# Attention of the second and third layer groups: one computation of the scores per head, exponentials with a bias per row, their transposes by TensorE

## The chip, the cores and the metric

The kernel runs on one NeuronCore of a Trainium2 chip. It is one launch. The metric is the device time of that launch in microseconds (us), taken as the median of several executions. A comparison of two kernels here can tell a difference of about 2% from none.

## What is computed

A decoder of twelve layers in four groups L0 to L3, each of attention, cross attention and a feed-forward part, over `x` of 8 samples x 256 tokens x 256 features and a context of 8 x 120 x 256, all in float32. Behind every layer stands `x = layernorm(x + layer(x))`. Three of the twelve layers are the subject here: L2a (causal attention), L2x (cross attention over 120 context tokens with one mask for all heads) and L3a (rotary attention without a mask). Each has 16 heads whose queries and keys are 16 wide; the values are 64 wide in L2a, 16 wide in the others.

```python
# L2a
q = (x @ Wq).reshape(B, T, 16, 16).transpose(0, 2, 1, 3)      # k likewise
v = (x @ Wv).reshape(B, T, 16, 64).transpose(0, 2, 1, 3)
scores = jnp.einsum('bhqd,bhkd->bhqk', q, k) / scale          # scale = sqrt(16)
scores = jnp.where(causal, -jnp.inf, scores)
ctx = jnp.einsum('bhqk,bhkd->bhqd', jax.nn.softmax(scores, axis=-1), v)
return ctx.transpose(0, 2, 1, 3).reshape(B, T, 1024) @ Wo
# L2x: masked with -1e9, weights * mask, divided by maximum(their sum, 1e-9)
# L3a: q, k, v = split(x @ W_qkv + b_qkv); q and k rotated; no mask; softmax over 256 keys
```

## The kernel before

The program runs in phases: a state scan (to 298 us), the "first" phase, a quantised feed-forward, the "second" phase (L2a, L2x, L2f; about 1115 to 1980 us), the "third" (L3a, L3x, L3f; to about 2430) and the routed experts. In the second and third phase four samples at a time are in work, one per *stream* (`STREAMS = 4`), the eight samples in two *turns*. A stream owns two of the eight PSUM banks, of 128 x 512 float32 each, and its own SBUF buffers. Streams start one after another, three steps apart (`LAG = 3`).

**What sets the order.** Every helper (`heads_pe`, `heads_act`, `heads_dve`) is a generator that yields a *place*, a number written by hand, ahead of each piece of work. `in_order()` (L82) merges the generators of the eight samples on each engine by these places. So each engine has one fixed order of pieces, and where a piece waits on a semaphore, all pieces behind it on that engine wait too. The places of a head layer come from the numbers given to `Heads(...)`.

**A head layer.** The projections leave q and k with tokens on the partitions (`q_tok`, `k_tok`), each head of 16 in a slot of 32 columns; column 16 of a slot (the "spare") is 1 for k. TensorE transposes both (`slots_pe`, L292, eight 128x128 transposes) to `qT`, `kT`, with a head's 16 features on partitions. Then `Heads` makes two passes over *units* of work. A unit is two heads of L2a or L3a, or four heads of L2x; a sample has 8 units in L2a and L3a and 4 in L2x, so a turn of four samples has 32, 16 and 32.

Pass 1, per unit: scores with queries on the partitions (L378, 16 rows of contraction; for the causal mask only the keys that a query tile can see), the mask added as a bf16 product with an identity (L312), and VectorE's maximum over the keys, negated, into the spare column of `q_tok` (L493). Nothing else is kept of these scores.

Between the passes q is transposed again (L292) with the maxima in it, and ScalarE copies it out (L453).

Pass 2, per unit: the scores once more, now with keys on the partitions (L404, 17 rows: the 17th is the ones column of k against the maxima of q, which subtracts them), the transposed mask (L312), ScalarE's exponential of whole banks with the scale in it (L466 for L2a and L3a, L461 for L2x), and the values with these exponentials as the moving operand (L351 for L2a, L334 for the others). The sum of a row comes out of TensorE too: in L2x and L3a through a ones column beside the values, in L2a through as many products again with a matrix of ones (also L351), which leave the sum on all 128 partitions. VectorE then takes the reciprocal of 128x256 (L506) and multiplies (L507) in L2a; in L2x and L3a it copies the values out (L502) and divides once at the end of the layer, after TensorE has transposed them back.

`Heads` also serves L1x in the first phase, with four banks per stream. The functions that the diff touches, as they stand before:

## Time and profile before

| | |
|---|---|
| median of 3 executions | 2625.06 us (2594.95 to 2627.23) |
| the profiled execution | 2617.35 us |
| its span in the profile | 2615.6 us |
| mean granted TensorE clock | 0.835 |
| TensorE (PE) busy | 2155.5 us, 82% |
| VectorE (DVE) busy | 1389.3 us, 53% |
| ScalarE (ACT) busy | 691.2 us, 26% |
| GpSimd (POOL) busy | 304.6 us, 12% |
| second phase, L2a to L2f | about 1115 to 1980 us |
| third phase, L3a to L3f | about 1980 to 2430 us |

The profile is of one execution; the times in it are microseconds from the start of its span. The granted clock is TensorE's, as a share of 2.4 GHz: it has two levels, 1.00 (2.4 GHz) and 0.50 (1.2 GHz), and a mean between them is a mixture in time. An engine is busy while an instruction of its own runs; register and semaphore instructions do not count. PEld is the loading of TensorE's weights, which overlaps PE. A float32 matmul stands twice in the trace, a bf16 one and a transpose once, so 4 score matmuls of a unit are counted as 8. In a timeline, a row joins neighbouring instructions of one kind, its duration runs to the modelled end of the last one, and overlaps the start of the next row; periods are better taken from start to start.

### The profile page before, as it was taken

The page shows a single profiled execution, that of the slowest core. Times are in us where ns is not written, and L with a number is a line of the kernel's source. Part 1 is how long each engine was busy: PE and PEld are TensorE (multiplying, and loading weights), DVE is VectorE, ACT ScalarE, POOL GpSimd, SP SyncE. Part 2 cuts the span into 40 slices and gives each one's busy share as a digit, 9 for nine tenths or more (in the row PEclk, how much of TensorE's full clock was granted, in tenths as well). Part 3 has the DMA queues.
Part 4 walks back from the last instruction along what each step waited for, and adds up shares of the span by engine and source line. Part 5 has one row for each costly group of instructions (what it writes and reads, how often), then busy time and mean ns, then how long its engine had stood idle before and what let it go on. Part 6 is the DMA issues. An engine that isn't in the chain of part 4 may idle for free. (4 is left out here: it accounts for less than half of the span.)

```text
span 2615.6 us, 37029 instructions
## 1 busy us (share of the span) xinstructions
PE 2155.5 (82%) x15011; PEld 1548.9 (59%) x15011; DVE 1389.3 (53%) x2725; ACT 691.2 (26%) x1215; POOL 304.6 (12%) x270
## 2 busy tenths in 40 slices
PE   7788788878875730769999999999998997998691
PEld 3555576666752310636678775678785766766461
DVE  6788644444445358625654424564136518928345
ACT  2122242433322263010311321221221232053232
POOL 0344300000000013050000000000002002002104
PEclk9999799999886865886897998798599559789796
DMA  5000342405001000030000000000002201000333
GB/s 164 1 1 0 113 151 119 161 31 191 1 1 36 0 0 0 1 109 1 2 5 12 1 1 1 1 2 1 1 1 57 66 1 42 7 2 17 114 108 115
DMA packets 66996, 106.97 MB, mean 41 GB/s; under 512 B 13943, under 2 KB 49102, under 8 KB 66830
## 3 DMA queue, kind: packets, MB, share of 16 engines
q1 hardware_dynamic: 63473, 96.14, 10.8%
q0 software_dynamic: 3072, 8.39, 1.1%
q8 instruction: 118, 1.93, 0.3%
q14 instruction: 45, 0.37, 0.0%
q10 hardware_dynamic: 288, 0.13, 0.0%
HBM read 52.30 MB, written 52.35 MB: 40 GB/s over the span
## 5 line engine op out<-in xcount | busy, mean ns | idle before, releaser
L493 DVE TENSOR_REDUCE second_qk<-banks 128x2 f32<-128x256 f32 (+1 forms) x192 | 103.8, 587 | 105.6 <-PE banks L312 105.2
L378 PE MATMUL banks<-second_kT,second_qT 16*128 16x120 f32 (+2 forms) x1024 | 148.1, 440 | 1.2 <-issue 1.2
L506 DVE RECIPROCAL second_r<-banks 128x256 f32<-128x256 f32 x64 | 112.4, 1756 | 61.3 <-PE banks L351 61.3
L378 PEld LDWEIGHTS banks<-second_kT,second_qT 16*128 16x128 f32 x1024 | 99.3, 275 | 22.2 <-issue 19.5
L404 PE MATMUL banks<-second_qT,second_kT 17*128 17x256 f32 (+2 forms) x768 | 110.0, 409 | 2.4 <-ACT second_qT L453 2.2
L1651 POOL TENSOR_TENSOR sq_out<-S,q 128x512 f32<-128x512 f32 x64 | 90.4, 1419 | 183.0 <-ACT S L1633 183.0
L244 POOL TENSOR_TENSOR second_rstd<-second_mv,minus_half 128x2 f32<-128x2 f32 x24 | 16.6, 690 | 799.7 <-DVE second_mv L232 799.7
L1583 PE MATMUL banks<-work,minus_same_block 128*128 128x512 f32 x128 | 71.8, 644 | 32.2 <-DVE work L1540 32.2
L404 PE MATMUL banks<-third_qT,third_kT 17*128 17x256 f32 x512 | 90.3, 547 | 4.5 <-ACT third_qT L453 4.5
L1672 PE MATMUL banks<-ident,gmax 128*1 128x128 f32 x5 | 1.7, 332 | 108.2 <-DVE gmax L1767 51.7
L404 PEld LDWEIGHTS banks<-second_qT,second_kT 17*128 17x128 f32 (+1 forms) x768 | 72.6, 204 | 29.1 <-issue 15.1
L466 ACT ACTIVATE second_PT<-banks 128x512 f32<-128x512 f32 (+1 forms) x128 | 55.8, 488 | 123.0 <-PE banks L312 123.0
L466 ACT ACTIVATE third_PT<-banks 128x512 f32<-128x512 f32 x128 | 68.2, 598 | 61.2 <-PE banks L404 61.0
L502 DVE COPY third_q_tok<-banks 128x128 f32<-128x128 f32 x64 | 18.7, 291 | 117.1 <-PE banks L334 116.2
L493 DVE TENSOR_REDUCE third_q_tok<-banks 128x4 f32<-128x1024 f32 x64 | 73.4, 1217 | 11.0 <-PE banks L378 11.0
L1633 ACT ACTIVATE S<-work 128x512 f32<-128x512 f32 x64 | 40.4, 631 | 145.3 <-DVE work L1548 145.3
L378 PE MATMUL banks<-third_kT,third_qT 16*128 16x256 f32 x512 | 77.0, 620 | 1.0 <-DVE third_qT L759 0.9
L203 ACT ACTIVATE second_xT<-banks 128x512 f32<-128x512 f32 x24 | 14.4, 599 | 238.8 <-PE banks L194 154.0
L244 POOL TENSOR_TENSOR first_rstd<-first_mv,minus_half 128x2 f32<-128x2 f32 x32 | 22.4, 700 | 452.2 <-DVE first_mv L232 452.2
L1586 PEld LDWEIGHTS banks<-v,spread 128*128 128x128 f32 x256 | 52.0, 203 | 37.7 <-issue 33.6
L453 ACT ACTIVATE second_qT<-banks 128x1024 f32<-128x1024 f32 x16 | 16.4, 1024 | 210.4 <-PE banks L292 210.4
L1596 PE MATMUL banks<-sq_out,collect 128*128 128x256 f32 x256 | 66.7, 398 | 6.2 <-POOL sq_out L1651 6.1
(474 smaller groups left out, 4942.0 us busy)
## 6 DMA issues: line engine op xcount, KB each, us to landing
rows<-zero_rows SPq DMA_DIRECT2D x4, 9728.0 KB, 30.4
xr<-rows SPq DMA_DIRECT2D x47, 128.0 KB, 2.0
rows<-yr SPq DMA_DIRECT2D x47, 128.0 KB, 1.7
first_mask_u<-in_mask SPq DMA_DIRECT2D x16, 240.0 KB, 2.9
first_maskT_u<-in_maskT SPq DMA_DIRECT2D x8, 480.0 KB, 5.8
xT_all<-in_xT SPq DMA_DIRECT2D x4, 512.0 KB, 7.3
x_all<-in_x SPq DMA_DIRECT2D x1, 2048.0 KB, 14.1
f<-in_w2f SPq DMA_DIRECT2D x2, 1024.0 KB, 8.3
```

The source lines that it names most:

```text
L244: pool.tensor_tensor(b.rstd[s][:, :], b.mv[s][:, :, 1], b.minus_half[:, :], ALU.pow)\
L378: last = pe.matmul(ps[:, bank, col:col + width], lhsT=qT[row(j, DH), c, t * P:(t + 1) * P], rhs=kT[row(j, DH), c, 0:width], start=(n + t = ...
L404: last = pe.matmul(ps[0:ks, bank, col + first:col + SEQ], lhsT=kT[row(j, DH + 1), c, o:o + ks], rhs=qT[row(j, DH + 1), c, first:SEQ], star ...
L466: act.activation(b.PT[s][:, 0:h.banks, lo:(k + 1) * SEQ], ps[:, 0:h.banks, lo:(k + 1) * SEQ], ACT.Exp, scale=h.scale).then_inc(g(L + "_e", ...
L493: dve.tensor_reduce(dst, src, X, ALU.max, negate=True).then_inc(g(L + "_mx", s), 1)
L502: dve.tensor_copy(dst, ps[:, h.value_bank, 0:h.per * P].rearrange("p (c n) -> p c n", n=P))\
L506: link(dve.reciprocal(ri, ps[:, h.sum_bank, 0:SEQ]))
L1583: pe.matmul(b.pst[:, bank, :], lhsT=b.minus_same_block[:, :], rhs=b.work[:, c, :], start=True, stop=False, skip_group_check=True)
L1586: last = pe.matmul(b.pst[:, bank, m * SEQ:(m + 1) * SEQ], lhsT=b.spread[:, 2 * i + m, :], rhs=at(b.v0, h, n), start=False, stop=True, skip ...
L1596: last = pe.matmul(b.pst[:, Y_BANK, h * SEQ:(h + 1) * SEQ], lhsT=b.collect[:, 2 * i + m, :], rhs=b.sq_out[:, c, m * SEQ:(m + 1) * SEQ], st ...
L1633: act.activation(b.S[:, h, 2 * i:2 * i + 2, :], two(b.work[:, c, :]), ACT.Tanh)\
L1651: pool.tensor_tensor(two(b.sq_out[:, c, :]), b.S[:, h, 2 * i:2 * i + 2, :], wide(at(b.q0, h, n)), ALU.mult).then_inc(g("s_q", n), 1)
```

## The change

`Heads` is kept for L1x alone (its order and its work there stay as they are). L2a, L2x and L3a use a new class `Units`, with one pass. Per unit:

1. TensorE: scores with queries on the partitions, as in pass 1, and the mask (L501, L513 of the new kernel).
2. VectorE: two reductions to the negated maxima, into a small tile `most` (L625).
3. ScalarE: one exponential per head and query tile (4 per unit in L2a and L3a, 8 in L2x), with the maximum as its bias and the row's sum accumulated into `ri` (L587). The result goes to a new buffer `P` in SBUF.
4. L2a only: VectorE's reciprocal of the unit's four sums per row (L630), and two multiplications of `P` by them on GpSimd (L609).
5. TensorE: transposes of `P` in 128x128 blocks, back into the unit's two banks (L527): 6 in L2a, 8 in L2x and L3a.
6. The copy out to `PT`: ScalarE the first bank (L593) and VectorE the second (L635); in L3a (`alone`) ScalarE both in one instruction.
7. TensorE: the values (L571 in L2a), without products for the sums. VectorE copies them out (L639).

The transposed masks, their loads and casts, the ones in the spare columns of k and v, and the second transposes of q with ScalarE's copies of them are gone. The scale is applied when q is copied out of its transposes. `xT` and the residual `r` now lie in the two halves of `P`. The scaling of the ternary weights on GpSimd is placed ahead of L2a's heads instead of 20 places into them. The core of the diff:

```diff
+def units_pe(pe, g, b, s, h, at):
...
+    for u, (chunks, js) in enumerate(h.work):
+
+        yield at + u * h.unit
...
+            pe.wait_ge(g(L + "_o", s), g.at(L + "_o", u))
+        for n, c in enumerate(chunks):
+            for t in range(TILES):
+                cols = h.columns(n, t)
+                for bank, j in enumerate(js):
+                    last = pe.matmul(ps[:, bank, cols], lhsT=qT[row(j, DH), c, t * P:(t + 1) * P],
+                                     rhs=kT[row(j, DH), c, 0:cols.stop - cols.start], start=(n + t == 0), stop=True,
+                                     skip_group_check=True)
...
+        last.then_inc(g(L + "_s", s), 1)
+
+
+        yield at + u * h.unit + h.at_turn
+        if h.halves == 2:
+            pe.wait_ge(g(L + "_p", s), g.at(L + "_p", TILES * (u + 1)))
+        else:
+            pe.wait_ge(g(L + "_e", s), g.at(L + "_e", len(h.cells) * (u + 1)))
+        for bank in range(2):
+            for n, t, k in h.blocks():
+                o, ks = h.keys[k]
+                lo, to = h.columns(n, t).start + o, (n + k) * SEQ + t * P
+                last = pe.transpose(ps[0:ks, bank, to:to + P], b.P[s][:, bank, lo:lo + ks], b.ident[:, :])
+            last.then_inc(g(L + "_pt", s), 1)
+
+        yield at + u * h.unit + h.at_value
+        pe.wait_ge(g(L + "_pT", s), g.at(L + "_pT", u + 1))
+        if not h.alone:
+            pe.wait_ge(g(L + "_pT2", s), g.at(L + "_pT2", u + 1))
+        values = values_of_heads if h.halves == 1 else values_of_halves
+        values(pe, b, s, h, v, chunks, js).then_inc(g(L + "_pv", s), 1)
...
+def units_act(act, g, b, s, h, at):
+    L, ps = h.L, b.ps[s]
+    for u, (chunks, js) in enumerate(h.work):
+        yield at + u * h.unit + h.at_exp
+        for at_j, n, t in h.cells:
+
+            cols = h.columns(n, t)
+            act.wait_ge(g(L + "_mx", s), g.at(L + "_mx", 2 * u + (2 if h.mask == "causal" else at_j + 1)))
+            head = 4 * chunks[n] + js[at_j]
+            act.activation(b.P[s][:, at_j, cols], ps[:, at_j, cols], ACT.Exp,
+                           bias=b.most[s][:, at_j, n * TILES + t:n * TILES + t + 1],
+                           accum_out=b.ri[s][:, t, head:head + 1]).then_inc(g(L + "_e", s), 1)
+        yield at + u * h.unit + h.at_out_of
+        banks, ks = (2 if h.alone else 1), h.keys[0][1]
+        act.wait_ge(g(L + "_pt", s), g.at(L + "_pt", 2 * u + banks))
+        act.activation(b.PT[s][0:ks, 0:banks, :], ps[0:ks, 0:banks, :], ACT.Copy).then_inc(g(L + "_pT", s), 1)
...
+def units_pool(pool, g, b, s, h, at):
+
+    for u, (chunks, js) in enumerate(h.work):
+        yield at + u * h.unit + h.at_share
+        pool.wait_ge(g(h.L + "_r", s), g.at(h.L + "_r", u + 1))
+        for t in range(TILES):
+            cols, head = h.columns(0, t), 4 * chunks.start + js[0]
+            exps = b.P[s][:, :, cols]
+            pool.tensor_tensor(exps, exps, b.ri[s][:, t, head:head + 2].unsqueeze(2)
+                               .to_broadcast([P, 2, cols.stop - cols.start]), ALU.mult).then_inc(g(h.L + "_p", s), 1)
+
...
+def units_dve(dve, link, g, b, s, h, at, floor=None):
...
+        yield at + u * h.unit + h.at_max
         dve.wait_ge(g(L + "_s", s), g.at(L + "_s", u + 1))
...
+        for part in range(2):
+            if h.mask == "causal":
+                src, dst = ps[:, 0:2, h.columns(0, part)], b.most[s][:, :, part]
...
             dve.tensor_reduce(dst, src, X, ALU.max, negate=True).then_inc(g(L + "_mx", s), 1)
+        if h.halves == 2:
+            yield at + u * h.unit + h.at_share
+            dve.wait_ge(g(L + "_e", s), g.at(L + "_e", len(h.cells) * (u + 1)))
+            head = 4 * chunks.start + js[0]
+            dve.reciprocal(ri[:, :, head:head + 2], ri[:, :, head:head + 2]).then_inc(g(L + "_r", s), 1)
+        if not h.alone:
+            yield at + u * h.unit + h.at_out_of
+            dve.wait_ge(g(L + "_pt", s), g.at(L + "_pt", 2 * u + 2))
+            ks = h.keys[0][1]
+            dve.tensor_copy(b.PT[s][0:ks, 1, :], ps[0:ks, 1, :]).then_inc(g(L + "_pT2", s), 1)
+        yield at + u * h.unit + h.at_output
         dve.wait_ge(g(L + "_pv", s), g.at(L + "_pv", u + 1))
...
+        if h.halves == 2:
+            dve.tensor_copy(b.oT[L][s][:, u, :], ps[:, 0, 0:SEQ]).then_inc(g(L + "_o", s), 1)
         else:
-            ri = b.r[s][:, 0, :]
-            link(dve.reciprocal(ri, ps[:, h.sum_bank, 0:SEQ]))
-            dve.tensor_tensor(b.oT[L][s][:, u, :], ps[:, h.value_bank, 0:SEQ], ri, ALU.mult)\
-               .then_inc(g(L + "_o", s), 1)
+            dst = b.oS[s][:, :, :].rearrange("p (c a) n -> p c a n", a=2)[:, chunks.start:chunks.stop, js[0] // 2, :]
+            dve.tensor_copy(dst, ps[:, 0, 0:h.per * P].rearrange("p (c n) -> p c n", n=P)).then_inc(g(L + "_o", s), 1)
     if h.halves == 1:
...
-        h2a = Heads("L2a", [(0, P), (P, P)], (1.6, 1.6, 1.6, 1.2, 1.2, 2.7), 2, "causal", banks=2, ob=0)
-        h2x = Heads("L2x", [(0, SK)], (2, 2, 2, 1.2, 1, 0.7), 1, "shared", banks=2)
+        h2a = Units("L2a", [(0, P), (P, P)], (1.1, 1.3, 1.7, 2.5, 0.9, 1, 0.9, 0.6), 2, "causal", ob=0)
+        h2x = Units("L2x", [(0, SK)], (1.4, 1.5, 2.8, 0, 1.1, 1, 0.6, 0.6), 1, "shared")
...
-        h3a = Heads("L3a", [(0, P), (P, P)], (1.7, 1.6, 1.7, 1.4, 1, 0.7), banks=2)
+        h3a = Units("L3a", [(0, P), (P, P)], (1.2, 1.5, 2, 0, 1.1, 1, 0.8, 0.6), alone=True)
```

The numbers of `Units` are the places between a unit's steps: scores, maxima, exponentials, share, transposes, copy out, values, output; their sum is a unit's length in places (10.0, 9.0, 8.2), and four streams run one `LAG` of 3 apart.

How this moves instructions. TensorE's order in the middle of L2a before, where pass 1 of one sample meets pass 2 of another (`second_kT`, `second_qT` are k and q transposed, `second_qk` holds q and k with tokens on the partitions, `causalb` and `causalTb` are the masks):

```order
L378 MATMUL banks<-second_kT,second_qT 128x128 x2
L378 MATMUL banks<-second_kT,second_qT 128x256 x2
L312 MATMUL banks<-causalb,identb 128x128 x4
L292 MATMUL banks<-ident,second_qk 128x128 x8
L351 MATMUL banks<-second_PT,second_vw 32x256 x4
L351 MATMUL banks<-second_PT,second_vw 32x128 x4
L351 MATMUL banks<-second_PT,ones 32x256 x4
L351 MATMUL banks<-second_PT,ones 32x128 x4
L404 MATMUL banks<-second_qT,second_kT 128x256 x2
L404 MATMUL banks<-second_qT,second_kT 128x128 x2
L312 MATMUL banks<-causalTb,identb 128x128 x4
L378 MATMUL banks<-second_kT,second_qT 128x128 x2
```

and in the middle of L2a after, half a round of the four streams (L501, L501, L513 are one unit's scores, here stream 2's and then 3's; L527 the transposes of streams 0 and 1; each pair of L571 one unit's values, of streams 3 and 0):

```order
L501 MATMUL banks<-second_kT,second_qT 128x128 x2
L501 MATMUL banks<-second_kT,second_qT 128x256 x2
L513 MATMUL banks<-causalb,identb 128x128 x4
L527 MATMUL banks<-ident,second_P 128x128 x6
L571 MATMUL banks<-second_PT,second_vw 32x256 x4
L571 MATMUL banks<-second_PT,second_vw 32x128 x4
L571 MATMUL banks<-second_PT,second_vw 32x256 x4
L571 MATMUL banks<-second_PT,second_vw 32x128 x4
L501 MATMUL banks<-second_kT,second_qT 128x128 x2
L501 MATMUL banks<-second_kT,second_qT 128x256 x2
L513 MATMUL banks<-causalb,identb 128x128 x4
L527 MATMUL banks<-ident,second_P 128x128 x6
```

What stood in two passes, a score unit in each, is now one mixture: between a unit's scores and its transposes stand some 12 rows of other streams, between its transposes and its values one other stream's values (two rows) or more.

ScalarE's order in the same place before (`second_qT` is the copy of q's second transposes, `second_PT` the exponentials):

```order
L466 ACTIVATE second_PT<-banks 128x2x256
L466 ACTIVATE second_PT<-banks 128x2x128
L453 ACTIVATE second_qT<-banks 128x1024
L466 ACTIVATE second_PT<-banks 128x2x256
L466 ACTIVATE second_PT<-banks 128x2x128
```

and after (`second_P` the exponentials, `second_ri` their sums, `second_PT` the transposed ones):

```order
L587 ACTIVATE second_P,second_ri<-banks,second_most 128x128 x2
L587 ACTIVATE second_P,second_ri<-banks,second_most 128x256 x2
L587 ACTIVATE second_P,second_ri<-banks,second_most 128x128 x2
L587 ACTIVATE second_P,second_ri<-banks,second_most 128x256 x2
L593 ACTIVATE second_PT<-banks 128x512
L587 ACTIVATE second_P,second_ri<-banks,second_most 128x128 x2
L587 ACTIVATE second_P,second_ri<-banks,second_most 128x256 x2
L593 ACTIVATE second_PT<-banks 128x512 x2
```

Two exponentials of a whole unit have become four, each waiting for `second_most`, with a copy out of the banks after every unit.

VectorE's order after, where a reciprocal of 128x256 and a multiplication (L506, L507) alternated before:

```order
L630 RECIPROCAL second_ri<-second_ri 128x2x2
L635 COPY second_PT<-banks 128x512
L630 RECIPROCAL second_ri<-second_ri 128x2x2
L625 TENSOR_REDUCE second_most<-banks 128x2 x2
L639 COPY second_qk<-banks 128x256
L635 COPY second_PT<-banks 128x512
```

Between two units' maxima VectorE now has the copy of a bank, the small reciprocal and the copy of the values, which belong to three other streams.

## Rows read from the trace of the kernel before

**Rows 1.** The page's first part: TensorE's busy time, share, instructions.

```profile
PE 2155.5 (82%) x15011; PEld 1548.9 (59%) x15011; DVE 1389.3 (53%) x2725; ACT 691.2 (26%) x1215; POOL 304.6 (12%) x270
```

**Rows 2.** Windows: head stages L2a, L2x, L2x, L3a, L3a; columns named in line one.

```profile
core 0: us, PE busy (x) PEld busy (x) DVE busy (x) ACT busy (x) POOL busy (x), PEclk, DMA share, GB/s
1178.70:1356.90 178.20, 176.60 (x1947) 121.44 (x1947) 106.64 (x134) 33.95 (x70) 0.00 (x0) 0.82 0.01 1
...
1382.30:1484.30 102.00, 99.65 (x1037) 79.21 (x1036) 37.78 (x82) 26.71 (x30) 0.69 (x1) 0.80 0.02 6
1791.60:1911.70 120.10, 118.13 (x1037) 90.76 (x1036) 37.69 (x82) 26.92 (x30) 0.69 (x1) 0.66 0.00 1
2013.70:2163.80 150.10, 145.60 (x1149) 102.26 (x1148) 62.35 (x106) 41.81 (x73) 0.69 (x1) 0.57 0.11 29
2247.10:2364.70 117.60, 113.34 (x1149) 84.36 (x1148) 60.77 (x98) 41.82 (x73) 0.72 (x1) 0.75 0.01 1
```

**Rows 3.** Windows of one kind of work each; granted clock third from last.

```profile
1200.00:1240.00 40.00, 40.00 (x228) 24.02 (x226) 19.45 (x38) 0.00 (x0) 0.00 (x0) 0.50 0.00 1
1262.00:1332.00 70.00, 70.00 (x1182) 49.38 (x1176) 56.28 (x53) 24.60 (x56) 0.00 (x0) 1.00 0.01 2
2015.00:2021.00 6.00, 5.77 (x47) 4.47 (x46) 4.40 (x8) 1.02 (x1) 0.00 (x0) 1.00 0.01 3
2080.00:2130.00 50.00, 50.00 (x464) 32.18 (x462) 5.54 (x19) 20.09 (x38) 0.00 (x0) 0.50 0.01 1
2320.00:2350.00 30.00, 30.00 (x496) 20.66 (x496) 5.84 (x20) 21.37 (x41) 0.00 (x0) 1.00 0.01 2
```

**Rows 4.** TensorE's timeline in L2a, passes 1 and 2: start us, duration us, then the instructions.

```profile
1240.65 1.65 PE L378 MATMUL banks<-second_kT,second_qT 16*128 16x128 f32 x8
...
1242.77 0.58 PE L378 MATMUL banks<-second_kT,second_qT 16*128 16x128 f32 x2
...
1265.68 0.86 PE L351 MATMUL banks<-second_PT,second_vw 128*32 128x256 f32 x16
1266.35 0.83 PE L351 MATMUL banks<-second_PT,ones 128*32 128x256 f32 x16
1267.12 0.92 PE L404 MATMUL banks<-second_qT,second_kT 17*128 17x256 f32 x8
...
1268.30 0.42 PE L351 MATMUL banks<-second_PT,second_vw 128*32 128x256 f32 x4
```

**Rows 5.** TensorE's timeline in L2x (pass 1) and L3a (scores, transposes, values).

```profile
1405.30 2.06 PE L378 MATMUL banks<-second_kT,second_qT 16*128 16x120 f32 x16
...
1408.21 0.57 PE L378 MATMUL banks<-second_kT,second_qT 16*128 16x120 f32 x2
...
2017.19 2.27 PE L378 MATMUL banks<-third_kT,third_qT 16*128 16x256 f32 x16
2019.39 1.09 PE L292 MATMUL banks<-ident,third_q_tok 128*128 128x128 f32 x8
2020.32 1.04 PE L292 MATMUL banks<-ident,third_k_tok 128*128 128x128 f32 x8
...
2330.42 0.65 PE L334 MATMUL banks<-third_PT,third_vn 128*32 128x128 f32 x16
2331.00 1.13 PE L404 MATMUL banks<-third_qT,third_kT 17*128 17x256 f32 x8
```

**Rows 6.** ScalarE's timeline: plain exponentials in L2a; with bias and row sum.

```profile
1266.71 0.87 ACT L466 ACTIVATE second_PT<-banks 128x512 f32<-128x512 f32 x2
...
2170.02 0.36 ACT L1020 ACTIVATE third_PT<-banks,third_nm 128x120 f32<-128x120 f32 x1 [0.79 <-DVE third_nm L1033]
...
2170.37 0.35 ACT L1020 ACTIVATE third_PT<-banks,third_nm 128x120 f32<-128x120 f32 x1
```

**Rows 7.** Groups of instructions: line, operation, shapes, count, busy us, mean ns, idle before.

```profile
L493 DVE TENSOR_REDUCE second_qk<-banks 128x2 f32<-128x512 f32 x32 | 21.8, 683 | 0.0
...
L1651 POOL TENSOR_TENSOR sq_out<-S,q 128x512 f32<-128x512 f32 x64 | 90.4, 1419 | 183.0 <-ACT S L1633 183.0
```

More of the change, by code:

```diff
@@ L43 @@
 DV2 = 64
+SCALE = DH ** -0.5
 class Signals:
@@ L341, in halves_of_two, with quarter_of @@
[L341 to L354 removed]
+def quarter_of(j, n):
+    return slice(j * SLOT, j * SLOT + n)
@@ L357, in heads_pe, with __init__ @@
+class Heads:
+    def __init__(self, L, places):
+        self.L, self.units = L, HC // 2
+        self.score, self.max, self.again, self.exp, self.value, self.output = places
+        self.second = self.units * (self.score + self.max)
+        self.third = self.second + 2.2
+        self.unit = self.again + self.exp + self.value + self.output
+        self.last = self.third + self.units * self.unit
+        self.length = self.last + 5.1
 def heads_pe(pe, g, b, s, h, at):
-    L, ps, v = h.L, b.ps[s], (b.vn if h.halves == 1 else b.vw)[s]
```

447 lines of the change are left out of this document (233 added, 214 removed), and 4 rows, old and new, of the table PER_SAMPLE.

## Prediction

> **What bounds the kernel now.** I read the shares of the whole span first, then one table of windows with the head stages as rows, then windows for the granted clock, and last TensorE's timeline inside one unit of each pass. TensorE is busy 82% of the span [rows 1] and 96 to 99% of five head stages (one turn of L2a, both turns of L2x and of L3a), where POOL hardly runs, ACT is busy 19 to 36% of the time and DVE 31 to 60% [rows 2]. So a head stage lasts as long as TensorE's instructions do, and two things set that: how many there are and which clock is granted. Pass 1 of L2a (nothing but 16-row scores and masks) has a granted clock of 0.50, the level of 1.2 GHz; pass 2 of the same stage has 1.00, 2.4 GHz [rows 3]. L3a's pass 2 has been seen at either level: 0.50 in the first turn, 1.00 in the second [rows 3], and the stage means of L2x (0.80, 0.66) and L3a (0.57, 0.75) go with their lengths, 102 and 120 us, 150 and 118 us [rows 2].
>
> Inside a unit: L2a's pass 1 starts a unit every 2.12 us at 1.2 GHz (1240.65 to 1242.77), pass 2 every 2.62 us at 2.4 GHz (1265.68 to 1268.30): values 0.67, sums by the ones 0.77, transposed scores and mask 1.18 [rows 4]. 32 units of each make 152 of the stage's 178 us; 26 are the fill, the q re-transposes and the drain.
>
> **What the change removes and adds on TensorE, per unit.** Removed: one of the two score computations with its mask, the products with ones in L2a, and the eight q re-transposes per sample. Added: six transposes of 128x128 per unit in L2a, eight in L2x and L3a. Eight f32 transposes take 0.93 us at full clock (2019.39 to 2020.32), 0.116 each; two L3a units of scores take 2.20 us (2017.19 to 2019.39), 1.10 each; 16 value matmuls of 128 columns take 0.58 us (2330.42 to 2331.00); a unit of L2x scores with its mask takes 2.91 us at 1.2 GHz (1405.30 to 1408.21), so an estimated 1.46 at 2.4 [rows 5]. Sums at full clock:
> - L2a: 1.18 + 0.70 + 0.67 = 2.55 us, against 2.12 + 2.62 = 4.74 before.
> - L2x: 1.46 + 0.93 + 0.58 = 2.97 us.
> - L3a: 1.10 + 0.93 + 0.58 = 2.61 us.
> At 1.2 GHz I double them: 5.1, 5.9, 5.2.
>
> **The other engines, per unit.** ACT: an exponential with bias and row sum over 120 columns follows the one before after 0.35 us (2170.02 to 2170.37), and two plain exponentials of 512 and 256 columns together take 0.87 us [rows 6]. I take 0.37 for 128 columns, 0.46 for 256, 0.5 for the copy of a bank, 1.0 for two. L2a: 2x0.37 + 2x0.46 + 0.5 = 2.2. L2x: 8x0.35 + 0.5 = 3.3. L3a: 4x0.46 + 1.0 = 2.8. ACT thus overtakes TensorE slightly in L2x and L3a, if the clock is full. DVE: a maximum over 512 columns takes 0.68 [rows 7]; I take 0.42 for 256, the same for the copies out, so 0.68 + 0.42 + 0.1 + 0.68 + 0.42 = 2.3 in L2a. The reciprocal of 128x256 a unit becomes one over four numbers a row, taken at 0.1. POOL: no row shows it multiplying 128x2x128 by a broadcast. The nearest is 1.42 us for 512 columns [rows 7]; per unit (256 and 512 columns) I take 2.2, bounded by 0.7 (half of that row for everything) and 3.0 (twice it and the queue's handling). POOL's only other work near L2a, scaling the ternary weights, has ended before the stage, as POOL's busy time of 0.00 in it shows [rows 2]; nothing is queued behind it there but the norms of the same samples. DMAs of context and weights keep their order; the two mask loads and the 16 small ACT writes of ones that go away are taken at nothing, since they lie beside TensorE's work on engines that are idle for over a third of these stages [rows 2].
>
> **The new wait.** A unit is now one chain over all engines with one P buffer and two PSUM banks: scores 1.2, maxima 1.1, exponentials 1.7, reciprocal 0.2, POOL 2.2, transposes 0.7, copies 0.7, values 0.7, copy out 0.4, and hand-overs of about 0.1: some 9.8 us in L2a. Four streams share it, so 2.45 us a unit would do, about as much as TensorE needs. But TensorE takes pieces in a written order. In L2a it runs S0 V1 T2 S1 V2 T3 S2 T0 V3 V0 S3 T1 (S scores, T transposes, V values, the digit a stream). From the end of S0 to T0 lie two score pieces, two value pieces and two transpose pieces, 2x1.18 + 2x0.67 + 2x0.70 = 5.1 us, where the chain needs 1.1 + 1.7 + 0.2 + 2.2 and four hand-overs, 5.6; from T0 to V0 only V3 lies, 0.67, where the copies need 0.8. Behind a late piece everything on TensorE waits, the other streams' scores too. Such gaps add up to 1 or 2 us in a round of four units, and ACT and DVE are not always free when asked, since their pieces too stand in a fixed order. I take 0.65 us of waiting a unit in L2a (3.2 us), and as much over TensorE in L3a (3.3); for L2x 0.5 over ACT's 3.3 (3.8).
>
> **Which clock.** This decides the sign. The stretches at 0.50 in the rows are 16-row scores alone, or L3a's pass 2 in the first turn; L2a's pass 2, a mix of scores (45% of its time), values and sums, holds 1.00. After the change scores are 1.18 of 2.55 us, 46% in L2a, 42% in L3a, 49% in L2x. And transposes do not bring the clock down by themselves: between 2015 and 2021 us TensorE does only transposes of q and k and 16-row scores, and the clock is 1.00 throughout [rows 3]. So the new mix looks like the stretches that held 2.4 GHz. The page "TensorE: Matmul & The Clock Gate" of the Trainium skill, section "Part 4: PE-mode transpose", says that the full clock does not engage for transposes, which do not count as busy in the same way. The trace does not bear that out in the 6 us just named, but there the engine came from long 128-row products, so it may still hold over a whole stage; I keep it as a rival.
>
> **The sum.** Ends of a stage: in L2a 26 us less 6 for the re-transposes of four samples, 20; in L2x and L3a 12, one chain and the output. After: L2a 32x3.2 + 20 = 122 us a turn, against 178: 56 saved, 112 in two turns. L2x 16x3.8 + 12 = 73, against 102 and 120: 29 + 47 = 76. L3a 32x3.3 + 12 = 118, against 150 and 118: 32 + 0 = 32. Together 220 us off the profiled execution's 2617.35 gives 2397; I say **2395**. That execution is 0.3% under the median of the three runs, so nothing is added for it.
>
> **The rivals.**
> - *Mixed clock*: L2a holds 2.4 GHz, half of the units in L2x and L3a run at 1.2. They then cost TensorE's doubled time: 16 units x (5.9 - 3.8) + 32 x (5.2 - 3.3) = 34 + 61 = 95 us more: about 2490. For it: L3a's own pass 2 at 0.50 [rows 3]; against it: that pass follows a long one of scores alone, which is gone.
> - *The chain sets the pace*: POOL at 3.0 and a queueing of one foreign piece on each of three engines make 14 to 15 us of a unit's chain, 3.7 a unit in L2a, 0.3 more in the others: 64x0.5 + 96x0.3 = 61, about 2455. Rows 2 leave room on all engines, but the written order leaves little slack.
> - *No waiting at all*: L2a 2.6, L2x 3.3, L3a 2.8: 64x0.6 + 32x0.5 + 64x0.5 = 86 less, about 2310.
> - *Transposes starve the clock* (the other side): the head stages run at 1.2 GHz throughout, TensorE being the bound with 5.1, 5.9 and 5.2 us a unit: L2a 32x5.1 + 20 = 183 a turn (10 us lost in two), L2x 16x5.9 + 12 = 106 (10 us saved), L3a 32x5.2 + 12 = 178 (89 lost): 89 more, about **2706**. L3a decides here, since before it has no sums by ones to lose. It turns slower as a whole once the low level covers nearly all of the head units. That is the time which the Trainium skill's sentence on transposes would give.
>
> **How the numbers follow.** Forecast with its own range of 2340 to 2440: 0.50. Mixed clock: 0.20. Chain: 0.15. No waiting: 0.05. Starved clock: 0.10. The range 2315 to 2530 leaves out the starved clock, the no-waiting case by a little and the worst of the mixed one. A measurement of this kernel tells about 2% from no change, so faster means under 2572 and slower over 2678: faster 0.84 (the first four, less 0.06 of the mixed case that falls within 2%), same 0.06, slower 0.10.
>
> **What would show it.** Right: in the profile after, windows of the L2a stage with a granted clock near 1.00 and a TensorE share of 75 to 85%, a score piece every 3.2 us, stages of about 122, 73 and 118 us, and the same times as before outside them. TensorE idle ahead of the transposes, released by POOL, shows the written order's gap; idle ahead of the values, released by ACT or DVE, the copies'. Wrong: a clock of 0.50 with TensorE busy all the time (starved clock); POOL over 3 us a unit; ACT's exponentials with row sums over 0.5 us each, which would make ACT the bound everywhere.

## The result and the profile after

The changed kernel takes 2429.8 us (median of 4 executions, 2423.0 to 2434.3) against 2625.3 us (4 executions, 2595.0 to 2627.2): a ratio of 0.929, with a 95% interval of 0.922 to 0.936, so 7.1% less. 2395 had been forecast, with a range of 2315 to 2530. The profiled execution took 2429.67 us, 187.7 us less than the profiled one before.

The page's first part, to compare with [rows 1]:

```profile
PE 1907.2 (79%) x13155; PEld 1390.7 (57%) x13155; DVE 1343.5 (55%) x2867; ACT 940.4 (39%) x2583; POOL 407.5 (17%) x390
```

TensorE lost 248 us of busy time (fewer instructions, and the same ones at a higher clock), ScalarE gained 249 and GpSimd 103. The head stages of the kernel after, first the two turns of L2a, then L2x, then L3a, each from its first scores to its last copy of values (columns as in [rows 2]):

```profile
1184.80:1315.80 131.00, 121.62 (x1242) 85.45 (x1242) 76.36 (x174) 74.23 (x290) 52.08 (x65) 0.97 0.01 1
1520.20:1654.10 133.90, 124.70 (x1243) 87.22 (x1243) 76.55 (x174) 74.37 (x290) 52.06 (x65) 0.95 0.01 1
1334.40:1412.90 78.50, 69.99 (x880) 59.25 (x880) 48.02 (x98) 59.23 (x282) 1.33 (x2) 0.96 0.03 8
1672.60:1750.90 78.30, 71.36 (x880) 60.32 (x880) 47.94 (x98) 59.44 (x282) 1.29 (x2) 0.93 0.01 2
1852.40:1974.50 122.10, 100.02 (x1120) 76.98 (x1120) 64.17 (x139) 94.51 (x293) 1.19 (x2) 0.92 0.13 36
2055.40:2179.30 123.90, 102.89 (x1120) 79.71 (x1120) 62.57 (x130) 94.68 (x293) 1.22 (x2) 0.89 0.01 1
```

Set against [rows 2], the turn of L2a that stands there went from 178 to 131 us, L2x from 102 and 120 to 78.5 and 78.3, L3a from 150 and 118 to 122 and 124. With L2a's other turn, which took 174 us before (1592.3 to 1766.5), the six stages are 174 us shorter, and some 13 us lie between them. The clock is the large difference: a mean of 0.89 to 0.97 where it was 0.57 to 0.82. In L2a and L2x it is seen in both turns. L3a's second turn, which had a mean clock of 0.75 before, became 6 us *longer*: the whole gain of L3a lies in its first turn.

In L2a the means of 0.97 and 0.95 come from one stretch near the start of each turn: from 1201.5 to 1208.4 us and from 1536.0 to 1549.7 us TensorE was busy all the time at 1.2 GHz.

Inside L2a, TensorE's timeline (start us, duration us, and the wait ahead in brackets):

```profile
1231.65 0.92 PE L501 MATMUL banks<-second_kT,second_qT 16*128 16x128 f32 x8
...
1233.46 0.86 PE L571 MATMUL banks<-second_PT,second_vw 128*32 128x256 f32 x16 [0.55 <-ACT second_PT L593]
...
1238.11 0.86 PE L571 MATMUL banks<-second_PT,second_vw 128*32 128x256 f32 x16 [0.35 <-DVE second_PT L635]
1238.90 0.92 PE L501 MATMUL banks<-second_kT,second_qT 16*128 16x128 f32 x8
1239.75 0.40 PE L513 MATMUL banks<-causalb,identb 128*128 128x128 bf16 x4
1239.99 0.82 PE L527 MATMUL banks<-ident,second_P 128*128 128x128 f32 x6
1240.74 0.92 PE L501 MATMUL banks<-second_kT,second_qT 16*128 16x128 f32 x8
...
1243.55 0.92 PE L501 MATMUL banks<-second_kT,second_qT 16*128 16x128 f32 x8
```

From 1231.65 to 1243.55 the four streams do one unit each: 11.90 us, 2.97 a unit. The pieces are 1.09 us of scores and mask (1238.90 to 1239.99), 0.79 of values (1238.11 to 1238.90) and a transpose piece of 0.75 to 0.80. TensorE stands still for 0.55 and 0.35 us of the round, and what it waits for is the copies of the transposes, not GpSimd: over the whole stage no wait of it stands ahead of the transposes. GpSimd's multiplications cost (group, shapes, count, busy us and mean ns, idle before):

```profile
L609 POOL TENSOR_TENSOR second_P<-second_P,second_ri 128x512 f32<-128x512 f32 x64 | 66.6, 1041 | 0.0
L609 POOL TENSOR_TENSOR second_P<-second_P,second_ri 128x256 f32<-128x256 f32 x64 | 39.3, 614 | 184.9 <-DVE second_ri L630 184.7
```

Together 1.66 us of GpSimd a unit, where 2.2 had been taken.

L3a's timeline shows what is left there:

```profile
1884.28 1.08 PE L559 MATMUL banks<-third_PT,third_vn 128*32 128x128 f32 x16 [1.58 <-ACT third_PT L593]
1885.29 3.06 PE L527 MATMUL banks<-ident,third_P 128*128 128x128 f32 x16
1888.28 1.13 PE L501 MATMUL banks<-third_kT,third_qT 16*128 16x256 f32 x8
...
1890.36 1.09 PE L527 MATMUL banks<-ident,third_P 128*128 128x128 f32 x8
1891.38 1.16 PE L501 MATMUL banks<-third_kT,third_qT 16*128 16x256 f32 x16
...
1898.01 1.08 PE L559 MATMUL banks<-third_PT,third_vn 128*32 128x128 f32 x16 [1.58 <-ACT third_PT L593]
```

A round takes 13.73 us (1884.28 to 1898.01), 3.43 a unit. In this round TensorE waits 1.58 us for ScalarE's copy of both banks, 0.55 us more for the same copy of another stream, and 0.54 us for VectorE's copy of the values. With the end of the long wait the clock falls. The values at 1884.28 take 1.01 us, where 16 of them take 0.57 at full clock (1893.09 to 1893.66), and the two transpose pieces that start at 1885.29 take 2.99 us, where one takes 1.02 (1890.36 to 1891.38): 1.4 us more in all. The window around them:

```profile
1884.50:1888.00 3.50, 3.50 (x31) 3.10 (x24) 0.29 (x1) 2.25 (x9) 0.00 (x0) 0.56 0.00 0
```

Such falls of 3 to 4 us come 6 times in L3a's first turn and 8 times in the second. Not every long wait has one behind it: behind the wait of 1.58 us that ended at 1872.08 the clock stayed at 1.00. L2x has them too. Of two equal waits of 1.93 us there, the one that ended at 1374.59 was followed by a fall and the one that ended at 1390.86 by none. What else it takes is not shown.

### The profile page after: what moved, and what is told of

It reads as the page before. It is cut to its first block and busy times, and to the rows that moved or that the text cites. A ratio compares the mean times of both kernels' runs of the same rounds, so it can differ in the third digit from the quotient of the medians.

```text
span 2427.9 us, 34921 instructions
## 1 busy us (share of the span) xinstructions
PE 1907.2 (79%) x13155; PEld 1390.7 (57%) x13155; DVE 1343.5 (55%) x2867; ACT 940.4 (39%) x2583; POOL 407.5 (17%) x390
## 5 line engine op out<-in xcount | busy, mean ns | idle before, releaser
L587 ACT ACTIVATE second_P<-banks,second_most 128x120 f32<-128x120 f32 (+2 forms) x512 | 193.3, 418 | 34.7 <-DVE second_most L625 29.8
L609 POOL TENSOR_TENSOR second_P<-second_P,second_ri 128x256 f32<-128x256 f32 (+1 forms) x128 | 102.7, 828 | 184.9 <-DVE second_ri L630 184.7
L625 DVE TENSOR_REDUCE second_most<-banks 128x2 f32<-128x256 f32 (+1 forms) x192 | 104.1, 584 | 52.6 <-PE banks L513 52.5
L625 DVE TENSOR_REDUCE third_most<-banks 128x2 f32<-128x512 f32 x128 | 81.1, 684 | 90.6 <-PE banks L501 90.4
L587 ACT ACTIVATE third_P<-banks,third_most 128x256 f32<-128x256 f32 x256 | 118.4, 492 | 15.3 <-DVE third_most L625 15.3
L587 ACT ACTIVATION_READ_ACCUMULATOR second_P<-banks,second_most 128x1 f32 x512 | 118.4, 233 | 0.0
L501 PE MATMUL banks<-second_kT,second_qT 16*128 16x120 f32 (+2 forms) x1024 | 99.6, 323 | 1.3 <-issue 1.1
L527 PE MATMUL banks<-ident,second_P 128*128 128x128 f32 (+1 forms) x640 | 97.2, 298 | 0.0
L527 PEld LDWEIGHTS banks<-ident,second_P 128*128 128x128 f32 (+1 forms) x640 | 77.1, 151 | 11.6 <-issue 11.4
L593 ACT ACTIVATE second_PT<-banks 128x512 f32<-128x512 f32 (+1 forms) x96 | 59.4, 625 | 62.2 <-PE banks L527 62.2
L527 PE MATMUL banks<-ident,third_P 128*128 128x128 f32 x512 | 81.0, 317 | 0.0
L635 DVE COPY second_PT<-banks 128x512 f32<-128x512 f32 (+1 forms) x96 | 66.1, 688 | 25.0 <-PE banks L527 23.9
L501 PEld LDWEIGHTS banks<-second_kT,second_qT 16*128 16x128 f32 x1024 | 66.8, 191 | 22.3 <-issue 17.4
L527 PEld LDWEIGHTS banks<-ident,third_P 128*128 128x128 f32 x512 | 69.8, 166 | 11.1 <-issue 11.1
```

What stands on the lines that cost most here:

```text
L501: last = pe.matmul(ps[:, bank, cols], lhsT=qT[row(j, DH), c, t * P:(t + 1) * P], rhs=kT[row(j, DH), c, 0:cols.stop - cols.start], start=(n ...
L527: last = pe.transpose(ps[0:ks, bank, to:to + P], b.P[s][:, bank, lo:lo + ks], b.ident[:, :])
L587: act.activation(b.P[s][:, at_j, cols], ps[:, at_j, cols], ACT.Exp, bias=b.most[s][:, at_j, n * TILES + t:n * TILES + t + 1], accum_out=b. ...
L593: act.activation(b.PT[s][0:ks, 0:banks, :], ps[0:ks, 0:banks, :], ACT.Copy).then_inc(g(L + "_pT", s), 1)
L609: pool.tensor_tensor(exps, exps, b.ri[s][:, t, head:head + 2].unsqueeze(2) .to_broadcast([P, 2, cols.stop - cols.start]), ALU.mult).then_i ...
L625: dve.tensor_reduce(dst, src, X, ALU.max, negate=True).then_inc(g(L + "_mx", s), 1)
```

## The experiments

Every ratio is to the kernel before, run on the same chip beside the variant. The times of single stages come from the profile of each variant. The variants ran on three chips, where the kernel before took 2609.5 us (128 rows, the copy split, no share, transposes twice), 2616.6 us (32 rows in pass 1 and in L3a, L3a in two passes, other places) and 2623.3 us (one copy). So a few us between two wholes say little, and stages are set beside them.

**128 rows in pass 1.** What would the two-pass kernel be worth at full clock? In the kernel before, the score products of pass 1 take all 128 partitions. They are then no longer the scores of one head, so k's spare column is set to zero and the maxima have no effect. Counts, columns and order stay.

```diff
-                    last = pe.matmul(ps[:, bank, col:col + width], lhsT=qT[row(j, DH), c, t * P:(t + 1) * P],
-                                     rhs=kT[row(j, DH), c, 0:width], start=(n + t == 0), stop=True,
+                    rows = row(j, DH) if h.banks == 4 else slice(0, P)
+                    last = pe.matmul(ps[:, bank, col:col + width], lhsT=qT[rows, c, t * P:(t + 1) * P],
+                                     rhs=kT[rows, c, 0:width], start=(n + t == 0), stop=True,
```

> The kernel before, in which pass 1's score products of L2a, L2x and L3a use all 128 partitions of q and k instead of one head's 16, and the ones in k's spare column are zeros, so that pass 1's maxima have no effect on the result. The instructions, their columns and their order are those of before. Theory 1 (most of what the change gained is clock: pass 1 of 16-row scores alone ran at 1.2 GHz, and drew parts of pass 2 with it): the clock rises to 1.00 in the head stages; a turn of L2a falls from 178 to about 32 x (1.1 + 2.62) + 26 = 145 us, L2x from 102 and 120 to about 79, L3a from 150 and 118 to about 111; together some 170 us, to about 2450, near the changed kernel's 2430. Theory 2 (the gain is the work that left: the second scores, the products with ones): no more than 30 us go, 2590 or more.

Measured: 2567.5 us (2552.0 to 2584.7), ratio 0.985 (0.978 to 0.992), which is within 2% of no change and between the two theories. The clock did what was said in L2a, and in L3a's second turn, but not in L3a's first. L2a's first turn and L3a's two:

```profile
1188.60:1352.10 163.50, 161.89 (x1950) 126.06 (x1949) 107.03 (x135) 33.95 (x70) 0.00 (x0) 1.00 0.01 2
1962.00:2120.30 158.30, 153.32 (x1151) 114.98 (x1151) 64.47 (x106) 41.84 (x73) 1.17 (x2) 0.77 0.10 28
2205.20:2331.80 126.60, 121.62 (x1152) 96.08 (x1151) 63.09 (x98) 41.83 (x73) 1.21 (x2) 1.00 0.01 1
```

L2a ran at 1.00 and still took 163.5 us. TensorE's timeline in pass 1:

```profile
1219.22 1.53 PE L379 MATMUL banks<-second_kT,second_qT 128*128 128x128 f32 x8
1220.59 0.39 PE L312 MATMUL banks<-causalb,identb 128*128 128x128 bf16 x4
1220.81 1.53 PE L379 MATMUL banks<-second_kT,second_qT 128*128 128x128 f32 x8
```

Eight score records take 1.37 us, and a unit 1.59, where the same records with 16 rows take 0.85 at the same clock (1238.90 to 1239.75 above). The two heads of a unit lie on different partitions (0 to 15 and 32 to 47, say), and their products overlap: at 1238.90 the records of the two heads start 7 ns apart. With all 128 rows in each, the records start one behind the other, 0.11 to 0.22 us apart. So this run changed two things at once. It says that a clock of 1.00 bought with lost overlap is worth little. It doesn't yet say what the clock is worth.

**32 rows in pass 1.** The same edit with `rows = DH if h.banks == 4 else SLOT` and `qT[row(j, rows), ...]`: the 32 partitions of a head's slot, so that two heads still lie apart.

> The kernel before, in which pass 1's score products of L2a, L2x and L3a use the 32 partitions of a head's slot instead of 16 (k's ones are zeros, so that the maxima have no effect). With 128 rows the clock was full but eight score records of 128 and 256 columns took 1.36 us instead of 0.85, since two heads' 16-row products no longer overlapped, and only 40 us were gained. With 32 rows two heads still stand in different partition groups. Theory 1 (the clock is what pass 1 loses): the overlap stays, the clock is 1.00 in pass 1, a unit of L2a's pass 1 falls from 2.12 to 1.1 us, and the whole to about 2450. Theory 2 (the second pass is expensive by its work, whatever the clock): 2560 or more, as with 128 rows.

Measured: 2531.3 us (2514.0 to 2540.0), ratio 0.964 (0.957 to 0.971), again between the two theories. In the order of the stages above, L2a, L2a, L2x, L2x, L3a, L3a:

```profile
1185.70:1339.70 154.00, 152.22 (x1950) 107.35 (x1950) 106.81 (x135) 33.94 (x70) 0.00 (x0) 0.98 0.01 2
1555.80:1706.70 150.90, 149.12 (x1950) 105.51 (x1950) 106.91 (x135) 33.94 (x70) 0.00 (x0) 1.00 0.01 2
1364.40:1448.50 84.10, 81.42 (x1039) 64.46 (x1039) 38.05 (x82) 26.71 (x30) 1.32 (x2) 1.00 0.03 8
1731.30:1815.40 84.10, 81.49 (x1040) 64.55 (x1040) 38.04 (x82) 26.71 (x30) 1.37 (x2) 1.00 0.01 2
1915.00:2059.60 144.60, 139.63 (x1152) 91.90 (x1152) 62.48 (x106) 41.82 (x73) 1.22 (x2) 0.69 0.11 31
2143.30:2288.30 145.00, 139.81 (x1152) 93.94 (x1152) 60.94 (x98) 41.82 (x73) 1.25 (x2) 0.67 0.00 1
```

```profile
1216.87 0.92 PE L379 MATMUL banks<-second_kT,second_qT 32*128 32x128 f32 x8
1217.72 0.40 PE L312 MATMUL banks<-causalb,identb 128*128 128x128 bf16 x4
1218.05 0.92 PE L379 MATMUL banks<-second_kT,second_qT 32*128 32x128 f32 x8
```

Here the overlap is kept: a unit of L2a's pass 1 takes 1.18 us (1216.87 to 1218.05) instead of 2.12 in [rows 4]. In the second phase theory 1 holds. The two-pass L2a takes 154 and 151 us at full clock, L2x 84 and 84. In L3a it doesn't: pass 1 is quicker, but pass 2, left as it was, now ran at 0.50 in *both* turns, 145 us each. That is most of what kept the whole at 2531 instead of 2450. It also shows that pass 2 of L3a falls to 1.2 GHz without a slow pass 1 ahead of it: from 1930 to 1950 us the clock was 1.00, from 1980 to 2030 it was 0.50, with TensorE busy all the time in both. Why this pass holds the full clock in some turns only stays open. For L2a and L2x together this splits the gain. Before 574 us (178 + 174 + 102 + 120), two passes at full clock 473, one pass 422: about 100 us of the 152 is clock, about 50 is the work that left, less the waits that came. A unit of the new L2a is 2.97 us, against 1.18 for pass 1 and 2.62 for pass 2.

**L3a in two passes.** The changed kernel with L3a's old passes, places and buffers.

```diff
-        h3a = Units("L3a", [(0, P), (P, P)], (1.2, 1.5, 2, 0, 1.1, 1, 0.8, 0.6), alone=True)
+        h3a = Heads_was("L3a", [(0, P), (P, P)], (1.7, 1.6, 1.7, 1.4, 1, 0.7), banks=2)
```

> The changed kernel with L3a as it was: two passes, its old places, its buffers. Theory 1 (each layer's gain is its own): L3a's turns take 150 and 118 us again, against 122 and 124, the whole 22 to 28 us more, about 2455, and L2a and L2x keep 131 and 78 us. Theory 2 (L3a's slow first turn before was only the clock's state on entry, which the changed second phase leaves otherwise): both turns about 118, the whole 2420 or less, so that the change in L3a brings nothing.

Measured: 2483.2 us, with three executions at 2483 to 2485 and one at 2454.9; ratio 0.945 (0.937 to 0.953). Both turns of L3a in the profiled one:

```profile
1845.70:1993.20 147.50, 142.79 (x1151) 100.57 (x1151) 62.41 (x106) 41.81 (x73) 1.24 (x2) 0.58 0.11 30
2078.10:2228.80 150.70, 145.77 (x1151) 102.69 (x1151) 60.94 (x98) 41.81 (x73) 1.25 (x2) 0.57 0.00 1
```

The profiled execution fits neither theory; the one at 2454.9 is where theory 1 puts the whole, but it has no profile. Both turns now ran pass 2 at 1.2 GHz, 147 and 151 us, so the change in L3a is worth 53 us in this surrounding, in one execution 25. The old second turn's 118 us was a level that pass 2 of L3a sometimes holds and sometimes not: it fell in both turns here and in the variant with 32 rows, and in one of two turns before and in the variant with 128 rows. The one-pass L3a took 122 and 124 us in the changed kernel, and within 1 us of that in the variant without GpSimd's share, below.

**Transposes twice.** The rival that would have made the kernel slower was that transposes do not hold the clock. Each transpose is issued twice, to the same place.

```diff
-                last = pe.transpose(ps[0:ks, bank, to:to + P], b.P[s][:, bank, lo:lo + ks], b.ident[:, :])
+                for again in range(2):
+                    last = pe.transpose(ps[0:ks, bank, to:to + P], b.P[s][:, bank, lo:lo + ks], b.ident[:, :])
```

> The changed kernel in which each transpose of the exponentials is done twice, to the same place: 6 more in a unit of L2a, 8 more in L2x and L3a. Theory 1 (transposes keep the clock like other work): the granted clock in the head stages stays at 0.95 or rises, and the time grows by their time less the idle time they fill: 64 x 0.6 + 32 x 0.5 + 64 x 0.4 = 80 us, about 2510. Theory 2 (transposes do not hold the clock, and the changed kernel just stays above the limit): half of the instructions are now transposes, stretches at 0.50 return in all head stages, and the time goes to 2650 or more.

Measured: 2504.2 us (2502.6 to 2509.1), ratio 0.963 (0.958 to 0.969), 74 us over the changed kernel. The first turns of L2a, L2x and L3a:

```profile
1188.80:1332.80 144.00, 140.53 (x1435) 105.60 (x1435) 77.54 (x174) 72.58 (x290) 52.10 (x65) 0.99 0.01 1
1351.20:1436.90 85.70, 80.36 (x1009) 70.45 (x1009) 48.20 (x98) 59.52 (x282) 1.38 (x2) 1.00 0.03 7
1888.00:2029.80 141.80, 126.56 (x1377) 104.93 (x1377) 64.20 (x139) 95.42 (x293) 1.26 (x2) 0.94 0.11 31
```

Theory 1 had said 2510. With 12 and 16 transposes a unit the clock is 0.99, 1.00 and 0.94, above that of the changed kernel. The rival falls for this mixture; a stretch of transposes alone was not run. The Trainium skill's statement that the full clock does not engage for transposes ("TensorE: Matmul & The Clock Gate", section "Part 4: PE-mode transpose") is not what these stretches show.

**Without GpSimd's share.** L2a's multiplication by the reciprocal sums is left out, and with it the division; the transposes wait for the exponentials alone.

```diff
-        if h.halves == 2:
-            pe.wait_ge(g(L + "_p", s), g.at(L + "_p", TILES * (u + 1)))
-        else:
-            pe.wait_ge(g(L + "_e", s), g.at(L + "_e", len(h.cells) * (u + 1)))
+        pe.wait_ge(g(L + "_e", s), g.at(L + "_e", len(h.cells) * (u + 1)))
...
-                yield from units_pool(pool, gn, b, s, h2a, at + causal + CAUSAL)
```

> The changed kernel without GpSimd's multiplication of L2a's exponentials by the reciprocal sums (the division is left out of L2a, all else stays). Theory 1 (L2a is paced by TensorE, 93% busy in its middle; GpSimd's 1.61 us a unit lie beside it): at most 6 us less, 2424 or more. Theory 2 (the chain of a unit, of which GpSimd is a fifth, sets L2a's pace or its 36 us of filling and draining): 64 units by 0.3 us, and 1.6 us at each end, about 20 to 25 us less, near 2407.

Measured: 2429.3 us (2423.4 to 2432.8), ratio 0.933 (0.928 to 0.939), the changed kernel's own time. L2a's first turn:

```profile
1185.10:1316.20 131.10, 121.72 (x1242) 85.52 (x1242) 76.40 (x174) 74.24 (x290) 0.72 (x1) 0.97 0.01 1
```

131 us, as with the share. GpSimd lies wholly beside other work. A link of 1.7 us taken out of a unit's chain changed nothing, and TensorE's waits in L2a are the same, 4.9 us for VectorE's copies and 3.3 for ScalarE's. The place of the transposes in TensorE's order did not move; that this is the reason is argued here, and the variant with other places bears it out.

**32 rows in L3a's scores.** Do the clock's falls in L3a cost time, and do they come from the rows? The change is `rows = SLOT if L == "L3a" else DH` in the score products.

> The changed kernel, in which L3a's score products use the 32 partitions of a slot instead of 16 (the added rows of k are zeros). In L3a the clock fell to 0.50 for 3.4 us once in each round of four units (13.8 us), and two runs of transposes there took 3.2 us instead of 1.9. Theory 1 (these falls cost time on the path, 1.7 us a round, 16 rounds): they vanish, L3a's turns go from 122 and 124 to about 109, the whole to 2403. Theory 2 (the falls lie in slack, ScalarE and the written order pace L3a): within 6 us of 2430, with or without the falls.

Measured: 2432.9 us (2431.3 to 2434.2), ratio 0.929 (0.923 to 0.935): no gain. The first turn of L3a:

```profile
1854.60:1976.60 122.00, 99.97 (x1120) 76.94 (x1120) 64.16 (x139) 94.39 (x293) 1.14 (x2) 0.92 0.13 36
```

The mean clock is 0.92 as in the changed kernel, and the falls are still there. So this run does not tell what they cost; an estimate from the timeline above is 14 of them at 1.4 us, some 20 of the 246 us. It tells that twice the rows, which lifted a stretch of scores and masks, do nothing against a fall that follows a wait.

**L3a's copy split.** `alone=True` is left out, so that ScalarE copies one bank and VectorE the other.

> The changed kernel with L3a's copy of the transposes split as in the other layers: ScalarE one bank, VectorE the other. In the changed kernel TensorE waited ahead of L3a's values for ScalarE's copy of both banks (12.8 us between 1875 and 1955 us, 12 times, up to 1.6 us). Theory 1 (this copy, queued behind other streams' exponentials, is what paces L3a): the unit falls from about 3.5 to 3.1 us, 64 units, 20 to 25 us less, about 2407, and the short falls of the clock in L3a go with the waits. Theory 2 (the written order paces it, whoever copies): within 5 us of 2430. Theory 3 (VectorE becomes late with copies behind two maxima of 0.68 us): 2440 or more.

Measured: 2422.9 us (2421.0 to 2426.9), ratio 0.932 (0.926 to 0.937): 7 us less, a third of what theory 1 said, and too little to tell from the spread of the executions. L3a's turns:

```profile
1845.30:1970.10 124.80, 104.94 (x1120) 81.21 (x1120) 85.49 (x171) 80.84 (x293) 1.23 (x2) 0.88 0.13 36
2051.10:2168.30 117.20, 98.79 (x1120) 76.44 (x1120) 83.92 (x162) 80.19 (x293) 1.22 (x2) 0.93 0.01 2
```

The second turn gained 7 us, the first lost 3. The wait moved: in a round of the second turn TensorE stood 0.96 us for VectorE's copy of the values and still 1.15 us for ScalarE's, 2.1 us where it was 2.7. The falls of the clock stayed.

**Other places.** If each engine has room and TensorE still waits, the order is what is wrong. New places for a unit's steps were found by following the order of one round with the durations measured above. L3a's copy is split here too.

```diff
-        h2a = Units("L2a", [(0, P), (P, P)], (1.1, 1.3, 1.7, 2.5, 0.9, 1, 0.9, 0.6), 2, "causal", ob=0)
-        h2x = Units("L2x", [(0, SK)], (1.4, 1.5, 2.8, 0, 1.1, 1, 0.6, 0.6), 1, "shared")
+        h2a = Units("L2a", [(0, P), (P, P)], (2.2, 4.1, 0.1, 2.5, 2.3, 0.5, 0.3, 0.6), 2, "causal", ob=0)
+        h2x = Units("L2x", [(0, SK)], (2.2, 3.5, 2.2, 0, 1.9, 0.1, 0.1, 1.6), 1, "shared")
...
-        h3a = Units("L3a", [(0, P), (P, P)], (1.2, 1.5, 2, 0, 1.1, 1, 0.8, 0.6), alone=True)
+        h3a = Units("L3a", [(0, P), (P, P)], (1.1, 1.6, 2.6, 0, 0.7, 2.5, 0.1, 1.4))
```

> The changed kernel with other places for the steps of a unit in L2a, L2x and L3a, found by following the order of one round with the measured durations, and L3a's copy split over ScalarE and VectorE: L2a (2.2, 4.1, .1, 2.5, 2.3, .5, .3, .6), L2x (2.2, 3.5, 2.2, 0, 1.9, .1, .1, 1.6), L3a (1.1, 1.6, 2.6, 0, .7, 2.5, .1, 1.4). Theory 1 (the written order leaves TensorE waiting in each round though every engine has room): a unit takes 2.65 us in L2a (now 2.97), 3.4 in L2x (now 4.1), 2.8 in L3a (now 3.5): 19 + 20 + 40 us less, about 2350. Theory 2 (what stands between the layers is upset by the longer units, or other engines come late): 2420 or more.

Measured: **2362.3 us** (2361.2 to 2363.9), ratio 0.902 (0.897 to 0.907), 67.5 us less than the changed kernel, 12 us over what theory 1 said and 58 under theory 2's bound. The first turns of L2a, L2x and L3a, then a stretch inside L2x:

```profile
1184.70:1310.60 125.90, 122.77 (x1243) 84.81 (x1243) 75.94 (x174) 72.61 (x290) 52.24 (x65) 0.97 0.01 1
1329.10:1400.80 71.70, 67.55 (x880) 56.06 (x880) 42.91 (x88) 58.20 (x282) 0.69 (x1) 1.00 0.03 8
1821.60:1923.90 102.30, 95.10 (x1120) 71.00 (x1120) 82.31 (x164) 79.32 (x293) 0.69 (x1) 1.00 0.16 43
1345.00:1380.00 35.00, 33.88 (x506) 27.50 (x506) 22.44 (x43) 35.00 (x190) 0.00 (x0) 1.00 0.01 2
```

```profile
1251.44 0.88 PE L527 MATMUL banks<-ident,second_P 128*128 128x128 f32 x6
1252.24 0.92 PE L501 MATMUL banks<-second_kT,second_qT 16*128 16x128 f32 x8
...
1253.42 0.86 PE L571 MATMUL banks<-second_PT,second_vw 128*32 128x256 f32 x16
1254.21 0.88 PE L527 MATMUL banks<-ident,second_P 128*128 128x128 f32 x6
```

In L2a TensorE repeats transposes, scores, values without a gap, 2.77 us a unit (1251.44 to 1254.21), which is the sum of its pieces. L2x went from 78 to 72 us, with ScalarE busy for all 35 us of the inner stretch: it is the bound there now. L3a went from 122 to 102 us at a clock of 1.00: with the long waits the falls of the clock went too. Seven short waits of at most 0.8 us for VectorE's copies of the values were left in the first turn, without a fall.

**Other places, one copy.** Which of the two did it in L3a? The same kernel with `alone=True` and L3a's places (1.5, 2.1, 4.3, 0, .2, 1.8, .7, 1.8).

> The kernel with other places (2362 us), with L3a's copy of both banks left to ScalarE in one instruction, as in the changed kernel, and places for that: L3a (1.5, 2.1, 4.3, 0, .2, 1.8, .7, 1.8). Theory 1 (the written order alone held L3a back; splitting the copy brought 7 us before and would bring little on top): L3a's turns within 3 us of the 102 and 103 with the split, the whole 2356 to 2368. Theory 2 (order and split are both needed, ScalarE with 2.8 us of work a unit being too near TensorE's 2.7): L3a's turns 110 or more, the whole 2378 or more.

Measured: 2371.3 us (2369.6 to 2376.5), ratio 0.906 (0.900 to 0.911). L3a's turns:

```profile
1824.30:1929.60 105.30, 100.63 (x1119) 72.62 (x1119) 61.78 (x132) 92.29 (x293) 0.69 (x1) 1.00 0.15 42
2013.50:2120.40 106.90, 103.56 (x1119) 75.22 (x1119) 60.34 (x123) 92.25 (x293) 0.72 (x1) 0.97 0.01 2
```

105 and 107 us: the order brought 17 us a turn without the split. The split, with the places that go with it, brought 3 to 4 more (102 and 103). Theory 1 is missed narrowly, by 3 us in the whole and by 1 in the second turn; theory 2 by 7 us in the whole and by 3 or more in a turn. The order held L3a back. How the 17 us divide between the waits and the falls of the clock, which went together, is not shown.

## Why the prediction held, and where its sizes were off

**The clock** was called the step that decides the sign, and the new mixture of scores, values and transposes did hold 2.4 GHz most of the time (0.97, 0.95 and 0.96, 0.93, then 0.92 and 0.89). The doubled transposes show that this was no narrow escape. Of the 152 us gained in L2a and L2x some 100 are clock, by the variant with 32 rows. The mixed clock, given 0.20, came in a weak form: single falls of 3 to 4 us, 14 of them in L3a and a few in L2x. The argument against it was that L3a's old pass 2 at 0.50 follows a long pass of scores alone. That is not borne out: with 128 and with 32 rows pass 1 ran at full clock, and pass 2 still fell to 0.50 behind it.

**The work per unit** was a little too low: L2a 2.77 us (1.09 + 0.79 + 0.80 and hand-overs) where 2.55 was said, since transposes and values took 0.80 and 0.79 instead of the 0.70 and 0.67 read from runs of one kind.

**The waiting**, 0.65 us a unit in L2a, was 0.20 (2.97 less 2.77). The two errors partly cancelled, to 2.97 against 3.2. So TensorE was 93% busy in the stage (121.62 of 131 us), where 75 to 85% had been given as the sign of being right. Of the two gaps that the prediction read out of the order, the smaller one came, ahead of the values, for the copies. The larger one, ahead of the transposes, did not. GpSimd needed 1.7 us instead of 2.2, and without GpSimd's link the stage was as long. In L2x and L3a the units took 4.07 (16.28 us a round, 1366.04 to 1382.32 in L2x's timeline) and 3.43, against 3.8 and 3.3. In both, long waits for ScalarE's copies (1.93 and 1.58 us) and falls of the clock stand in the round; the falls were not in the sum.

**The ends of L2a's stage** were the term mis-sized most: 36 us (131 less 32 x 2.97), not 20. They are not idle. From 1288 to 1316 us TensorE is 98% busy, 22 us of that with L2a's own output products of three samples (98 records of L391). In the kernel before 17 us of such products (74 of L443) fell into its last 30 us. The rest of them stand behind the stage, between L2a and L2x (1356.9 to 1382.3 us before, 1315.8 to 1334.4 after):

```profile
L443 PE MATMUL banks<-ao,second_qk 128*128 128x256 f32 x56 | 12.4, 379 | 0.0
...
L391 PE MATMUL banks<-ao,second_qk 128*128 128x256 f32 x32 | 7.1, 381 | 0.6 <-DVE second_qk L639 0.6
```

The first line is the kernel before, the second the kernel after. So 24 records, 5.3 us, moved from behind the stage into its end, and with them 8 records, 2.0 us, of the context's products for L2x. Another 3.4 us, 6.9 in the second turn, is an estimate of what the stretch at 1.2 GHz near the start cost: half its length. The remaining 5 us or so were not followed up. By taking the units off the stage's length and calling the rest fill and drain, the prediction carried over a term that holds other work than the units. L2a's stages gained 88 us instead of 112.

**Outside the stages** nothing was forecast, and some 13 us came. They lie between L2a and L2x, which were 25.4 and 25.1 us apart before and 18.6 and 18.5 after, and they are the same products: the border moved. Stage and gap together, L2a's two turns gained 101 us.

**L2x and L3a** gave 65 and 22 us instead of 76 and 32.

**L3a's second turn** was forecast at 118 both before and after, and so at no gain. Measured in one profile that is right to 6 us, by luck. The runs show that 118 was not the old kernel's price: its pass 2 has also run at 1.2 GHz in the second turn. The prediction took one execution's clock for the stage's property.

**The written order** was put as 0.65 us a unit of waiting that has to be borne, with a chance of 0.05 for none at all, at 2310 us. The variant with other places shows that much of it did not have to be borne: 2362 us, with no wait left inside L2a's rounds and short ones in L3a's.

## What to carry to other kernels

Read the granted clock by stage before counting instructions: here a pass of products with 16 contraction rows, with little between them, cost nearly twice its work, and of what the change gained in L2a and L2x two thirds was clock. With in-order engines and several streams, look whether the one that waits is waiting for work that is late or for work whose place is late; if taking a link out of the chain changes nothing, try the order. What remains when the units are taken off a stage's length has to be looked at, not carried over.
